# The first eight tiles by two chunk pairs, gather first and store last in a block's queue, and W1's first chunks loaded during the output projection

## The chip, the cores and the metric

The kernel runs on all 8 cores of one Trainium2 chip (two dies, cores 0 to 3 and 4 to 7), each with its own part of the output and no exchange between them. The metric is the device time of the slowest core in microseconds, the median over the runs.

## What is computed

One transformer layer in float32 on 8192 tokens of width 2048: `x + attention(layernorm(x))`, then `x + moe(layernorm(x))`.

```python
q = relu(proj(Wq)); k = relu(proj(Wk)); v = proj(Wv)      # 32 heads of 64
kv = einsum('bhsd,bhse->bhde', k, v)                      # linear attention, no softmax
out = einsum('bhsd,bhde->bhse', q, kv) / clip(q . sum(k), 1e-6)
x = x + out @ Wo + bo
...
scores = xf @ gate_w.T + gate_b + bias                    # 8 experts, top 2, softmax of the two
h = silu(xf @ w1[e].T + b1[e]);  y = h @ w2[e].T + b2[e]  # hidden width 1408
out = sum over the two experts of gate * y
```

## The kernel before

Each core owns 1024 tokens, but `kv` needs K and V of all 8192, and every core computes all of them. So the largest stage is the same on each core.

**K and V (from the start to about 2098 us).** The tokens lie transposed in 64 tiles `xt` of 128 tokens (1 MB each, float32); the core's own eight come first. Wk and Wv are cut into four column chunks each, c = 0 to 7 (even K, odd V), cast to bfloat16 while GpSimd's (POOL's) queue loads them, 2 MB in SBUF each. TensorE works in *steps*: step i is one tile by one chunk, 16 matmuls of 128x512 (L931). Four tiles by eight chunks are a group of 32 steps: the four tiles by chunk 0, then by chunk 1, and so on; 16 groups, 512 steps. After each pair of chunks `kv_products` (L887) adds k times v into PSUM. A tile passes: load by SP (`xt_slot`, two buffers), sum over the features on VectorE (`sum_x`, one reduce, L531, and five small operations that split the sum into three bfloat16 parts, L523 to L527), a matmul with ones (`sums`, L903), `mean_bc` by ScalarE (L761), subtraction by VectorE (L543), cast by ScalarE (`centred`, L775) into `xc_slot`, squares by ScalarE (`squared`, L781), their sum on VectorE (L548, and parts again), a matmul with ones (L908; for the own tiles also L913), square root, reciprocal. `sums_after` says after which step TensorE does which tile's mean and deviation: for (m, v) the mean of tile m and the deviation of tile v. ScalarE evacuates each step (L804 for K, L807 for V) and runs the same order of steps. VectorE does, tile by tile: reciprocal, subtraction, sum of the next tile, sum of squares. SP stores the own centred tiles to `xct` and waits for `sq_red` before it loads into a buffer. From step 32 on POOL issues 56 casts of the other weights to bfloat16 copies in DRAM (`wqb`, `wob`, `w1b`, `w2b`), paced by `pace()`, one per 7.5 steps.

**Query and output projection (to about 2247 us).** Wq and Wo from the copies; the residual rows `x1_tile` t = 0 to 7 lie in RM (t = 0, 1), in RW 0 to 16384 (t = 2 to 5) and further up. TensorE does tile t's four column blocks (L995), transposes and gates (L1007, L1019). SP stores `xn2` (normalised rows) and `out` (residual) of each tile; then, after the last, loads the first expert's W1 (`w1p`, three chunks), biases and W2 (`w2p`, three chunks). Routing then makes for each of 23 blocks of 128 rows the token indices and the expert, on VectorE.

**Expert blocks (to the end).** Block b: gather of 128 rows (`xg`), transposes (L1059), W1 in three chunks (`first`, L1076), bias, silu, transposes (L1088), W2 in three chunks (`second`, L1103), bias (L741), gate (L874), rows added to `out` in DRAM (`add_rows`, L482). A block without waits takes 20.5 us. The blocks are sorted by expert, and weights lie in one buffer only. POOL issues a load (L466) of every chunk for every block, as soon as the block before has used it; where the expert stays the same, the indices are out of range and nothing is moved, but the load is issued and waited for. In iteration b it issues, in order: b1 of b+1, W1 chunk 0 of b+1, b2 of b, W1 chunks 1 and 2 of b+1, gather of b+2, `add_rows(b-1)`, W2 chunks 0 to 2 of b+1.

## Time and profile before

| | us |
|---|---|
| runs | 2865.73, 2869.42, 2891.07 |
| median | 2869.42 |
| profiled run | 2879.26 |
| its span, slowest core (core 5) | 2877.6 |
| spans of the eight cores | 2860.4 to 2877.6 |
| TensorE, matmuls | 2606.4 busy (91%) |
| VectorE | 1056.8 (37%) |
| ScalarE | 790.5 (27%) |
| GpSimd | 313.2 (11%) |

All rows are of core 5, in us from the start of its span. Busy time is a sum over a whole program whose stages have different limits, so it is read by stretch. A row of the timeline gives the start, the duration, the engine, the line and the operation, with the number of instructions merged in it, and in brackets how long the engine stood idle before it and what released it. "Landing" is the time from a transfer's issue to its completion.

### The profile page before, as it was taken

Reading aid. Unit: us, or ns where it says so; the run is one execution under the profiler, and the core shown is the slowest. Engines: PE = TensorE matmul, PEld = TensorE weight load, DVE = VectorE, ACT = ScalarE, POOL = GpSimd, SP = SyncE. Lnnn points to the kernel's source line nnn. Section 1 sums busy time; section 2 is a strip of 40 time slices with the busy share of each in tenths; the row PEclk is TensorE's granted clock in tenths of the full one; section 3 lists DMA queues with packets and bytes.
Section 4 is the critical chain, followed back from the end, with each engine's and each line's share of the span. In section 5 each row is a group of like instructions: output and inputs, shape, how many; then the busy total and the mean of one; then the engine's idle time right before and its main releaser. Section 6 shows DMA issues by size and latency. Waiting matters only on the chain.

```text
span 2877.6 us, 35470 instructions; the slowest of 8 cores (2860.4 to 2877.6 us)
## 1 busy us (share of the span) xinstructions
PE 2606.4 (91%) x13737; PEld 1248.2 (43%) x13737; DVE 1056.8 (37%) x1437; ACT 790.5 (27%) x1074; POOL 313.2 (11%) x303
## 2 busy tenths in 40 slices
PE   1399999999999999999999999999999478887798
PEld 0144444444444444444444444444444234443344
DVE  4344344444444444344444344301345322222132
ACT  1133333333333333333333333312422111111111
POOL 1000000000000000000000000000030134444343
PEclk8599999999999999999999999999999699999899
DMA  9914877666776666766676763034142688899950
GB/s 181 174 46 79 125 110 118 117 103 96 118 109 111 115 104 97 117 100 113 115 112 96 116 98 80 15 117 161 59 154 101 209 219 224 233 274 283 272 97 11
DMA packets 57268, 372.72 MB, mean 130 GB/s; under 512 B 22128, under 2 KB 22400, under 8 KB 34192
## 3 DMA queue, kind: packets, MB, share of 16 engines
q0 software_dynamic: 36144, 243.51, 49.9%
q1 hardware_dynamic: 20960, 126.94, 12.5%
q8 instruction: 113, 1.85, 0.3%
q14 instruction: 51, 0.42, 0.1%
HBM read 647.27 MB, written 150.00 MB: 277 GB/s over the span
## 4 chain that ended last, share of the span: by engine, by line
PE 84%; DMA 11%; DVE 3%; issue 1%; ACT 1%; POOL 0%; DVEq 0%; POOLq 0%; SPq 0%; ACTq 0%
PE PS L931 61%; PE PS L1103 6%; PE PS L1076 5%; PE PS L955 4%; PE PS L995 4%; DMA RM<-b2b,RB 3%; DMA RM<-xt 3%; PE PS L887 2%; DMA RW<-w2b,RB 2%; DMA RW<-w1b,RB 1%; DMA RX<-w2b,RB 1%; DVE RM L548 1%; PE PS L1059 1%; DVE RM L531 0%; DMA RX<-xn,RB 0%
## 5 line engine op out<-in xcount | busy, mean ns | idle before, releaser
L931 PE MATMUL PS<-RW,RX 128*128 128x512 bf16 x8192 | 1792.7, 381 | 1.4 <-ACT RM L807 0.8
L931 PEld LDWEIGHTS PS<-RW,RX 128*128 128x128 bf16 x8192 | 800.3, 98 | 961.8 <-issue 19.0
L548 DVE TENSOR_REDUCE RM<-RM 128x128 f32<-128x2048 f32 x64 | 233.5, 3648 | 429.4 <-ACT RM L781 429.3
L804 ACT ACTIVATE RM<-PS,rstd 128x512 bf16<-128x512 f32 x256 | 175.8, 687 | 669.1 <-PE PS L931 669.1
L531 DVE TENSOR_REDUCE RM<-RM 128x128 f32<-128x2048 f32 x64 | 233.9, 3654 | 305.8 <-DMA RM<-xt 305.8
L807 ACT ACTIVATE RM<-PS,rstd 128x512 bf16<-128x512 f32 x256 | 175.9, 687 | 546.4 <-PE PS L931 546.4
L1103 PE MATMUL PS<-RW,RM 128*128 128x512 bf16 x736 | 179.6, 400 | 76.6 <-DMA RW<-w2b,RB 76.6
L1076 PE MATMUL PS<-RW,RX 128*128 128x512 bf16 (+1 forms) x1104 | 229.6, 365 | 8.5 <-DMA RW<-w1b,RB 7.5
L1076 PEld LDWEIGHTS PS<-RW,RX 128*128 128x128 bf16 x1104 | 107.2, 98 | 120.3 <-issue 15.6
L874 ACT ACTIVATE RM<-RM,RB 128x2048 f32<-128x2048 f32 x23 | 46.1, 2003 | 388.5 <-DVE RM L741 388.5
L543 DVE TENSOR_TENSOR RM<-RM 128x2048 f32<-128x2048 f32 x64 | 146.7, 2292 | 15.2 <-ACT RM L761 14.6
L1103 PEld LDWEIGHTS PS<-RW,RM 128*128 128x128 bf16 x736 | 72.9, 102 | 164.1 <-issue 95.7
L775 ACT CAST RX<-RM 128x1024 bf16<-128x1024 f32 x128 | 132.3, 1036 | 10.2 <-DVE RM L543 10.2
L781 ACT ACTIVATE RM<-RM 128x1024 f32<-128x1024 f32 x128 | 133.7, 1048 | 0.4
L995 PE MATMUL PS<-RW,RX 128*128 128x512 bf16 x512 | 114.0, 381 | 0.8 <-DVE RX L572 0.8
L955 PE MATMUL PS<-RW 128*128 128x512 bf16 x512 | 113.0, 379 | 0.0
L741 DVE TENSOR_TENSOR RM<-PS,RM 128x512 f32<-128x512 f32 x92 | 57.1, 683 | 141.8 <-PE PS L1103 93.5
L540 DVE RECIPROCAL rstd<-std 128x1 f32<-128x1 f32 x63 | 10.3, 164 | 259.3 <-ACT std L763 242.9
L714 DVE TENSOR_TENSOR RM<-PS,RM 128x512 f32<-128x512 f32 (+1 forms) x69 | 44.6, 646 | 131.4 <-PE PS L1076 131.4
L903 PE MATMUL PS<-RM,cb 128*128 128x128 bf16 x192 | 21.6, 222 | 73.9 <-DVE RM L527 73.9
L723 DVE COPY RM<-PS 128x512 bf16<-128x512 bf16 (+1 forms) x69 | 27.3, 396 | 158.1 <-PE PS L1088 158.1
L441 POOL DMA_DIRECT2D w1b<-w x24 | 12.2, 509 | 650.6 <-PE PS L931 650.6
(143 smaller groups left out, 1299.6 us busy)
## 6 DMA issues: line engine op xcount, KB each, us to landing
RM<-xt SPq DMA_DIRECT2D x64, 1024.0 KB, 11.2
w1b<-w POOLq DMA_DIRECT2D x16, 2048.0 KB, 22.3
w2b<-w POOLq DMA_DIRECT2D x16, 2048.0 KB, 22.1
w1b<-w POOLq DMA_DIRECT2D x8, 1536.0 KB, 16.7
w2b<-w POOLq DMA_DIRECT2D x8, 1536.0 KB, 16.9
RW<-wk POOLq DMA_DIRECT2D x4, 2048.0 KB, 67.9
RW<-wv POOLq DMA_DIRECT2D x4, 2048.0 KB, 81.4
wqb<-wq POOLq DMA_DIRECT2D x4, 2048.0 KB, 22.7
```

The lines of the kernel that those rows point to most:

```text
L531: step(E.reduce_sum(xsum, xt_slot(n).rearrange("p (dt k) -> p k dt", dt=NDT), axis=AX.X))
L543: E.tensor_tensor(xv, xv, mean_bc(n).unsqueeze(1).to_broadcast([128, NDT, 128]), ALU.subtract).then_inc(sub_done, 1)
L548: ins = E.reduce_sum(qsum, xt_slot(n).rearrange("p (dt k) -> p k dt", dt=NDT), axis=AX.X)
L775: E.copy(xc_slot(n)[:, 1024 * h:1024 * h + 1024], xt_slot(n)[:, 1024 * h:1024 * h + 1024]).then_inc(xc_rdy, 1)
L781: E.activation(sl, sl, AF.Square).then_inc(sq_done, 1)
L804: E.activation(k_slot(q, t), bank(bk), AF.Relu, scale=rstd[:, n:n + 1]).then_inc(bank_evac, 1)
L807: E.activation(v_slot(q, t).rearrange("p (a k) -> p a k", k=130)[:, :, 0:128], bank(bk).rearrange("p (a k) -> p a k", k=128), AF.Identity, ...
L931: ins = E.matmul(bank(bk), xc_slot(n)[:, 128 * dt:128 * dt + 128], wspace(c)[:, 512 * dt:512 * dt + 512], start=(dt == 0), stop=(dt == NDT ...
L955: ins = E.matmul(bank(o + c), wq_pair(p)[:, 128 * dt:128 * dt + 128], xcT(dt, c), start=(dt == 0), stop=(dt == NDT - 1))
L995: ins = E.matmul(bank(bk), attnT(p)[:, 128 * t:128 * t + 128], wo_pair(p)[:, 512 * c:512 * c + 512], start=(p == 0), stop=(p == NPAIR - 1))
L1076: ins = E.matmul(bank(c, z - a), xTb(b)[:, 128 * dt:128 * dt + 128], w1p[c][:, (z - a) * dt:(z - a) * dt + z - a], start=(dt == 0), stop=( ...
L1103: ins = E.matmul(bank(4 + c), hT[:, 128 * ht:128 * ht + 128], w2p[g][:, 2048 * (ht - h0) + 512 * c: 2048 * (ht - h0) + 512 * c + 512], sta ...
```

## The change

**Start.** The first eight tiles are worked through by pairs of chunks (`PASSES`): chunks 0 and 1 for tiles 0 to 3, chunks 2 and 3 for tiles 0 to 3, 0 and 1 for tiles 4 to 7, 2 and 3 for them, then 4 and 5, 6 and 7 for both fours, 64 steps as before. Tile 0's load is first in SP's queue, chunk 0's in POOL's. Tiles 2 to 5 get buffers of their own (in the place of chunks 6 and 7) and are loaded two by two: 2 and 3 once chunk 0 is in, 4 and 5 once chunk 1 is in; POOL issues chunk 1 after tiles 2 and 3 have landed and chunk 2 after tiles 4 and 5, chunks 6 and 7 after the squares of tiles 3 and 5 are summed. The means and deviations of these tiles use banks 3 to 5 and semaphores of their own; TensorE does the mean of tile n+1 and the deviation of tile n after steps 0 to 3, then the mean of tile 5 and the deviation of 4 after step 6, and so on after 9 and 12, and the deviation of 7 after 15. ScalarE casts and squares tiles 4 to 7 after it has evacuated steps 4, 7, 10, 13. The stores to `xct` come after the load of tile 9. Tiles 8 to 15 get new places in `sums_after`, as shown; from group 3 on they are the old ones.

**VectorE's sums.** Each reduce over 16 x 128 becomes additions: three of 512 elements, one of 256 and one of 128 for the tile, one each of 1024, 512, 256 and 128 for the squares.

**Casts.** `pace()` starts at step 84 with 7 steps between two, so the last is issued at step 469 instead of 444.

**Output projection.** `w1p[0]` and `w1p[1]` move to RW 0 to 16384, the place of the residual tiles 2 to 5, and are loaded when these are stored, after the stores of tiles 4 and 6. W2's second and third chunk are loaded after the first gather has landed.

**Blocks.** The gather of b+2 goes ahead of W1's chunk 0, `add_rows(b-1)` behind W2's three chunks; `ybuf` has three buffers.

```diff
     def xt_slot(n):
+        if 2 <= n < 6:
+            return RW[:].bitcast(F32)[:, 24576 + 2048 * (n - 2):24576 + 2048 * (n - 2) + 2048]
         return RM[:, 2048 * (n % 2):2048 * (n % 2) + 2048]
...
-    w1p = [RW[:, 16384:24576], RW[:, 24576:32768], RW[:, 40960:47104]]
+    w1p = [RW[:, 0:8192], RW[:, 8192:16384], RW[:, 40960:47104]]
...
     def ybuf(b):
-        return RM[:, 2048 * (b % 2):2048 * (b % 2) + 2048]
+        if b % 3 == 2:
+            return RW[:].bitcast(F32)[:, 8192:10240]
+        return RM[:, 2048 * (b % 3):2048 * (b % 3) + 2048]
...
+    FIRST = 8
+    PASSES = []
+    for q, (j, n0) in enumerate([(0, 0), (1, 0), (0, 4), (1, 4), (2, 0), (2, 4), (3, 0), (3, 4)]):
+        PASSES += [(2 * j, n0, q), (2 * j + 1, n0, q)]
+    for g in range(2, NG):
+        PASSES += [(c, 4 * g, 4 * g + c // 2) for c in range(8)]
...
+    sums_after = {48: (8, None), 50: (9, None), 57: (None, 8), 59: (10, None), 61: (None, 9),
+                  63: (11, None), 64: (None, 10), 66: (None, 11), 70: (12, None), 76: (13, 12), 82: (14, 13), 88: (15, 14)}
...
+            at = {8: (52, 53, 54, 55), 9: (54, 55, 56, 57), 10: (61, 62, 62, 63),
+                  11: (64, 64, 65, 65)}.get(m, (i + 2, i + 3, i + 4, i + 5))
+            for h in range(2):
+                centred_at.setdefault(at[h], []).append((m, h))
+                squared_at.setdefault(at[2 + h], []).append((m, h))
...
+        E.dma_start(out=xt_slot(0), in_=xt[0]).then_inc(xt_in[0], 16)
         E.dma_start(out=cb[:], in_=cbf).then_inc(const_in, 16)
...
+        E.dma_start(out=xt_slot(1), in_=xt[1]).then_inc(xt_in[1], 16)
+        E.dma_start(out=gbb[:, 0:NE], in_=gate_b.to_broadcast([128, NE])).then_inc(bias_in, 16)
+        E.dma_start(out=gbb[:, NE:2 * NE], in_=bias_e.to_broadcast([128, NE])).then_inc(bias_in, 16)
+        for h in range(2):
+            E.wait_ge(w_in[h], 16)
+            for n in range(2 + 2 * h, 4 + 2 * h):
+                E.dma_start(out=xt_slot(n), in_=xt[n]).then_inc(xt_first[n - 2], 16)
+        for n in range(6, NKT):
+            E.wait_ge(sq_red, n - 5 if n < 8 else n - 1)
             E.dma_start(out=xt_slot(n), in_=xt[n]).then_inc(xt_in[n % 2], 16)
+            if n == FIRST + 1:
+                for k in range(NTT):
+                    E.wait_ge(xc_rdy, 2 * k + 2)
+                    E.dma_start(out=xct[k], in_=xc_slot(k)).then_inc(xct_out, 16)
...
-        for t in range(NTT - 1):
+        for t in range(NTT):
             E.wait_ge(ln2_nat, t + 1)
             E.dma_start(out=xn2[128 * t:128 * t + 128, :], in_=xn2_t(t)).then_inc(xn2_out[t % 2], 16)
-            E.dma_start(out=out[128 * t:128 * t + 128, :], in_=x1_tile(t)).then_inc(out_head if t < 2 else out_init, 16)
+            E.dma_start(out=out[128 * t:128 * t + 128, :], in_=x1_tile(t)
+                        ).then_inc(out_init[t // 2], 16)
+            if t == 4:
+                E.wait_ge(out_init[1], 32)
+                E.dma_start(out=w1p[0], in_=w1b[0][0:128, :]).then_inc(we_first[0], 16)
+            if t == 6:
+                E.wait_ge(out_init[2], 32)
+                E.dma_start(out=w1p[1], in_=w1b[1][0:128, :]).then_inc(we_first[1], 16)
+                E.wait_ge(bb_cast, 32)
+                E.wait_ge(xb_rdy, NTT)
+                E.dma_start(out=b1_bc(0), in_=b1b[0:1, :].to_broadcast([128, FF])
+                            ).then_inc(b_first, 16)
+                E.dma_start(out=b2_bc, in_=b2b[0:1, :].to_broadcast([128, D])).then_inc(b_first, 16)
         E.wait_ge(wo_mm, 4 * NTT)
-        E.dma_start(out=w1p[0], in_=w1b[0][0:128, :]).then_inc(we_first[0], 16)
...
-        E.dma_start(out=w1p[1], in_=w1b[1][0:128, :]).then_inc(we_first[1], 16)
...
         for i in range(3):
+            if i == 1:
+                E.wait_ge(xg_in[0], 16)
             E.dma_start(out=w2p[i], in_=w2b[i][0:128, :]).then_inc(we_first[3 + i], 16)
-        E.dma_start(out=out[128 * t:128 * t + 128, :], in_=x1_tile(t)).then_inc(out_init, 16)
...
-        E.memset(v_all, 1.0).then_inc(vones, 1)
-        for c in range(8):
+        def load_chunk(c):
             w = wk if c % 2 == 0 else wv
             E.dma_start(out=wspace(c), in_=w[c // 2]).then_inc(w_in[c], 16)
+
+        load_chunk(0)
+        E.memset(v_all, 1.0).then_inc(vones, 1)
+        for n in range(2):
+            E.wait_ge(xt_first[n], 16)
+        load_chunk(1)
+        for n in range(2, 4):
+            E.wait_ge(xt_first[n], 16)
+        for c in range(2, 8):
+            if c >= 6:
+                E.wait_ge(sq_red, 4 if c == 6 else 6)
+            load_chunk(c)
...
         def pace():
-            E.wait_ge(proj_mm, 32 + (15 * m) // 2)
+            E.wait_ge(proj_mm, 84 + 7 * m)
...
+            if b + 2 < NB:
+                E.wait_ge(xT_mm, 2 * b + 2)
+                gather(b + 2)
+            if b + 1 < NB:
                 E.wait_ge(w1_mm, 3 * b + 1)
                 load(w1p[0], w1b[0], widx, b + 1, last_row, we_in[0])
             if b >= 1:
                 for c in range(1, 3):
                     E.wait_ge(w1_mm, 3 * b + c + 1)
                     load(w1p[c], w1b[c], widx, b + 1, last_row, we_in[c])
-            if b + 2 < NB:
-                E.wait_ge(xT_mm, 2 * b + 2)
-                gather(b + 2)
-            if b >= 1:
-                add_rows(b - 1)
-            if b + 1 < NB:
                 for g in range(3):
                     E.wait_ge(w2_mm, 3 * b + g + 1)
                     load(w2p[g], w2b[g], widx, b + 1, last_row, we_in[3 + g])
+            if b >= 1:
+                add_rows(b - 1)
         add_rows(NB - 1)
 
...
+            xt_wait(E, n)
+            x4 = xt_slot(n)
+            step(E.tensor_tensor(xhalf, x4[:, 0:512], x4[:, 512:1024], ALU.add))
+            step(E.tensor_tensor(xhalf, xhalf, x4[:, 1024:1536], ALU.add))
+            step(E.tensor_tensor(xhalf, xhalf, x4[:, 1536:2048], ALU.add))
+            step(E.tensor_tensor(xhalf[:, 0:256], xhalf[:, 0:256], xhalf[:, 256:512], ALU.add))
+            step(E.tensor_tensor(xsum, xhalf[:, 0:128], xhalf[:, 128:256], ALU.add))
+            in_parts(xsum, n, xpart, xpart_rdy)
+
+        def sum_squares(n):
+            E.wait_ge(sq_done, 2 * n + 2)
+            sq = xt_slot(n)
+            for k in (1024, 512, 256):
+                step(E.tensor_tensor(sq[:, 0:k], sq[:, 0:k], sq[:, k:2 * k], ALU.add))
+            E.tensor_tensor(qsum, sq[:, 0:128], sq[:, 128:256], ALU.add).then_inc(sq_red, 1)
+            E.wait_ge(sq_red, n + 1)
+            in_parts(qsum, n, qpart, qpart_rdy)
...
-            if b >= 2:
-                E.wait_ge(y_out, 16 * (b - 1))
+            if b >= 3:
+                E.wait_ge(y_out, 16 * (b - 2))
...
+        def first_tile(n):
+            for h in range(2):
+                centred(n, h)
+            for h in range(2):
+                squared(n, h)
+
+        mean_out(0)
+        for n in range(4):
+            first_tile(n)
+            mean_out(n + 1)
+            dev_out(n)
+            project_out(n)
+        for i in range(4, NI):
+            project_out(i)
+            if i in (6, 9, 12):
+                mean_out(i // 3 + 3)
+                dev_out(i // 3 + 2)
+            if i == 15:
+                dev_out(7)
+            if i in (4, 7, 10, 13):
+                first_tile((i - 4) // 3 + 4)
             if i in sums_after:
                 m, v = sums_after[i]
                 sums_out(m, v)
...
+            for m, h in centred_at.get(i, ()):
+                centred(m, h)
+            for m, h in squared_at.get(i, ()):
+                squared(m, h)
...
             ins.then_inc(proj_mm, 1)
-            if c % 2 == 0 and t == 0 and i > 0:
-                kv_products(i // 8 - 1)
+            if i < 4:
+                mean_first(i + 1)
+                dev_first(i)
+            if i in (6, 9, 12):
+                mean_first(i // 3 + 3)
+                dev_first(i // 3 + 2)
+            if i == 15:
+                dev_first(7)
+            if i % 4 == 0 and i > 0 and PASSES[i // 4 - 1][0] % 2 == 1:
+                kv_products(PASSES[i // 4 - 1][2])
```

## Rows read from the trace of the kernel before

**Rows 1.** By stretch: us, busy time (instructions) of PE to POOL, clock, DMA, GB/s.
```profile
0.00:140.00 140.00, 26.11 (x103) 10.85 (x104) 53.05 (x63) 22.09 (x33) 9.74 (x16) 0.71 0.94 182
...
371.00:2098.00 1727.00, 1725.89 (x8916) 818.23 (x8914) 666.45 (x761) 569.02 (x803) 35.00 (x53) 1.00 0.60 104
...
2281.00:2751.00 470.00, 376.42 (x2055) 185.01 (x2055) 115.75 (x207) 64.22 (x70) 179.29 (x170) 0.91 0.89 243
```

**Rows 2.** What TensorE waited for: us in total, times, longest.
```profile
PE PS L1103 <- DMA RW<-w2b,RB: 76.6, 9, 11.9
...
PE PS L908 <- DVE RM L527: 46.7, 6, 25.6
PE PS L1059 <- DMA RX<-xn,RB: 17.1, 1, 17.1
```

**Rows 3.** Timeline of the first 40 us: start, us, engine and line.
```profile
11.89 3.58 DVE L531 TENSOR_REDUCE RM<-RM 128x128 f32<-128x2048 f32 x1 [2.49 <-DMA RM<-xt]
...
15.90 0.29 DVE L524 TENSOR_TENSOR RM<-RM 128x128 f32<-128x128 f32 x1
...
19.62 2.29 DVE L543 TENSOR_TENSOR RM<-RM 128x2048 f32<-128x2048 f32 x1 [2.38 <-ACT RM L761]
...
38.70 5.35 PE L931 MATMUL PS<-RW,RX 128*128 128x512 bf16 x16
```

**Rows 4.** Issue of chunk 0, then landings: chunks of Wk, tiles until 260 us.
```profile
4.75 0.74 POOL L419 DMA_DIRECT2D RW<-wk  x1
...
DMA to landing us min/median/max: 22.9/67.9/112.3
...
DMA to landing us min/median/max: 5.0/7.8/24.1
```

**Rows 5.** V's evacuations until 380 us (last is step 63's); TensorE's steady steps.
```profile
L807 ACT ACTIVATE RM<-PS,rstd x32: 687/687/688, 143.2 to 370.3; 128x512 bf16<-128x512 f32 x32
...
317.06 27.79 PE L931 MATMUL PS<-RW,RX 128*128 128x512 bf16 x128
...
345.86 27.79 PE L931 MATMUL PS<-RW,RX 128*128 128x512 bf16 x128
```

**Rows 6.** Timeline from 166 to 174 us, around the sum after step 11.
```profile
166.53 1.05 ACT L781 ACTIVATE RM<-RM 128x1024 f32<-128x1024 f32 x1
...
173.23 0.22 PE L908 MATMUL PS<-cb,RM 128*128 128x1 bf16 x3 [3.77 <-DVE RM L527]
...
173.59 19.98 PE L931 MATMUL PS<-RW,RX 128*128 128x512 bf16 x80
```

**Rows 7.** Chain of waits: the first gather; then a gather alone, landing.
```profile
2264.61 13.75 DMA RX<-xn,RB
...
DMA to landing us min/median/max: 4.4/4.4/4.4
```

**Rows 8.** GpSimd's issues from 2397 to 2411 us: gather, store, W1 of next block.
```profile
2397.66 0.99 POOL L460 DMA_INDIRECT RX<-xn,RB  x1 [0.27 <-issue]
2398.92 1.62 POOL L482 DMA_INDIRECT out<-RM,RB  x1 [0.27 <-issue]
...
2410.63 0.99 POOL L466 DMA_INDIRECT RW<-w1b,RB  x1 [1.19 <-PE PS L1076]
```

**Rows 9.** From issue to landing of these three, in this order.
```profile
DMA to landing us min/median/max: 19.2/19.2/19.2
...
DMA to landing us min/median/max: 22.9/22.9/22.9
...
DMA to landing us min/median/max: 28.4/28.4/28.4
```

**Rows 10.** TensorE at two new experts: W2's first chunk, next block's W1, last change.
```profile
2428.73 4.98 PE L1103 MATMUL PS<-RW,RM 128*128 128x512 bf16 x16 [10.59 <-DMA RW<-w2b,RB]
...
2440.80 7.07 PE L1076 MATMUL PS<-RW,RX 128*128 128x512 bf16 x32
...
2728.06 5.50 PE L1103 MATMUL PS<-RW,RM 128*128 128x512 bf16 x16 [8.63 <-DMA RW<-w2b,RB]
```

More of the change, by code:

```diff
@@ L250, in build_nc @@
     xt_in = [sem("xt_in%d" % i) for i in range(2)]
+    xt_first = [sem("xt_first%d" % i) for i in range(4)]
     xct_out = sem("xct_out")
@@ L257, in build_nc @@
     xn2_out = [sem("xn2_out%d" % i) for i in range(2)]
-    out_head = sem("out_head")
-    out_init = sem("out_init")
+    out_init = [sem("out_init%d" % i) for i in range(NTT // 2)]
     we_in = [sem("we_in%d" % i) for i in range(6)]
@@ L477, in add_rows @@
             if b == 0:
-                E.wait_ge(out_head, 16 * 2)
-                E.wait_ge(out_init, 16 * (NTT - 2))
+                for i in range(NTT // 2):
+                    E.wait_ge(out_init[i], 32)
             else:
@@ L781, in squared, with project_out @@
             E.activation(sl, sl, AF.Square).then_inc(sq_done, 1)
[L783 removed]
+        E.wait_ge(const_in, 32)
         E.wait_ge(vones, 1)
[L785 to L795 removed]
+        def project_out(i):
+            c, n, q = place_of(i)
             bk = 6 + uses[0] % 2
@@ L812, in scalar_program @@
                 sums_out(m, v)
-                if m is not None and i < 4:
-                    for h in range(2):
-                        centred(m, h)
-                    for h in range(2):
-                        squared(m, h)
-            for d, part in ((2, centred), (3, centred), (4, squared), (5, squared)):
-                m = sums_after[i - d][0] if i - d >= 4 and i - d in sums_after else None
-                if m is not None:
-                    part(m, d % 2)
+            for m, h in centred_at.get(i, ()):
+                centred(m, h)
+            for m, h in squared_at.get(i, ()):
+                squared(m, h)
         def q_out(p):
```

225 lines of the change are left out of this document (134 added, 91 removed).

## Prediction

> **What bounds the kernel now.** I read the busy time by stretch first. From 371 to 2098 us TensorE is busy 1725.9 of 1727 us [rows 1]: nothing done beside it there can be felt. In the first 140 us it is busy 26 us at a mean granted clock of 0.71, with the DMA engines busy 94% of the time; from 2281 to 2751 us it is busy 376 of 470 us [rows 1]. So the time to win lies in the start, at the seam before the expert blocks, and in the blocks. TensorE's waits name the releasers [rows 2]: W2's chunks from DRAM (76.6 us in 9 waits), VectorE's last parts of a sum of squares (46.7 us in 6), and one wait of 17.1 us for the first gather.
>
> **Start, first data.** The sum of tile 0 starts at 11.89 and its subtraction at 19.62 [rows 3], 7.7 us later. Tile 0's load moves from fourth after the small ones to first and now shares nothing with them, so it lands near 8; it is not what decides. Chunk 0 took 22.9 us to land from an issue at 4.75 [rows 4]; issued at 1.2, ahead of the memset, it lands near 24.1, and tile 1, which shared the engines with it and came with it (VectorE took it up at 27.56), the same. A tile takes 5.0 us when alone, 24.1 beside chunks [rows 4]; tiles 2 to 5 now go alone, so they are early. Tiles 6 and 7 share with chunk 2, at worst 24 us each after about 50, so 98 for the second, which is just when it is wanted.
>
> **VectorE's beat.** A float32 tensor_tensor takes 0.29 us at 128 elements and 2.29 at 2048 [rows 3]: 1.04 ns an element and 0.16 fixed. No row shows 256, 512 or 1024; by the line between these two they are 0.42, 0.69 and 1.22 (bounds: 0.29 and 2.29). The new sum over 16 rows is 3 x 0.69 + 0.42 + 0.29 and five gaps of 0.1, 3.3 in place of 3.6 [rows 3], with 1.7 for the three parts 5.0. The sum of squares is 1.22 + 0.69 + 0.42 + 0.29 and gaps, with the parts 4.8. With the subtraction (2.4) and the reciprocal (0.2) a tile takes 12.4 us. Tile 1's sum is ready at 29.1, tile 0's squares at 33.9, so the subtractions end at 36.4 (tile 1), 61.2 (tile 3) and 73.6 (tile 4). ScalarE casts 2.1 later, and step 3 (tile 3 by chunk 0) runs from 63.3 to 68.9: the first steps are at 1.2 GHz, 5.35 us for 16 matmuls [rows 3] where the steady ones need 27.79 / 8 = 3.47 [rows 5]. Step 4 waits for tile 3's squares (61.2 + 0.3 + 5.0 + 4.8) and starts at 72. Before, step 3 ran at 134.3. Chunk 1, issued only once tiles 2 and 3 are in (about 32), lands near 47; chunks 2 and 3 near 76 and 90. Steps 8 and 12 want them at about 92 and 107: the casts are hidden, and cost what they are late from there on.
>
> **Steps 4 to 15.** Here three engines wait for each other. ScalarE centres and squares tile 4 only after it has evacuated step 4 (its program order), 0.7 + 4 passes of 1.04 [rows 5, 6]; only then can VectorE sum the squares (4.8), and TensorE wants that sum after step 6. So three steps cost 3.47 + 4.8 + 4.8 + 0.6 = 13.7 us with a wait of 1.3 to 2.4 in them, or 15.6 where the first step is at the low clock. Four groups from 72 end at 127 to 134.6, and step 16 may add 2.6 for a low clock: 127 to 137; I take 134, half of the groups slow.
>
> **Steps 16 to 63.** 48 steps at 28.8 us per 8, key-value products and sums among them (317.06 to 345.86) [rows 5]: 172.8. The sums after steps 50 and 59 come before VectorE is ready by 1.3 and 1.5: tile 10's load starts when tile 9's slot partner is squared and takes 5.0. Step 63 ends at 134 + 172.8 + 2.8 = 309.6, where it ended at 370.3 [rows 5]: -60.7.
>
> **What is given back after step 63.** The wait is the one of [rows 6]: the last square ends at 167.58, its sum and parts are ready at 173.1, TensorE has waited 3.77 us, and its next 80 matmuls take 19.98 where five steps are 17.35: 2.6 more for the clock. Sums after steps 76, 82 and 88 stand again six steps behind the tile's mean, with the last squares in the step before: 5.5 is now 4.9, so waits of 3.1, 3.1 and, with key-value products (1.0) before it, 2.2. After step 64: squares end 2.1 after step 63, plus 4.8, less 4.7 of TensorE's work, 2.2. After step 66: tile 12's load (5.0 to 5.9) starts only when tile 10 is summed and VectorE sums tile 12 first, so 6.8 (at least 4.1, if the load is no matter). Together 17.4; the three long ones bring 2.6 of clock each and the two of 2.2 half of one, 9.2 in all. Before there was no such wait after step 63. The start is worth -60.7 + 26.6 = **-34** (bounds -25 to -47: 127 or 137 for step 15, 4.1 or 6.8, clock after none or all of the waits).
>
> **Nothing for.** The later weight casts (first at step 84, last at 469 of 512, each 7 steps, 25.2 us, against about 22 us of transfer as the page shows): hidden behind 43 steps, and only if they ran past step 488 would they meet the loads of Wq. VectorE's shorter sums in steady state: TensorE is full there [rows 1]. W1's first two chunks in the output projection: TensorE's wait at block 0 is for the gather, not for W1 [rows 2]; the two loads stand in SP's queue behind stores that landed a tile before. The third y buffer: a wait for a store by DMA is not among the large ones.
>
> **The seam.** The gather took 13.75 us [rows 7], behind W1, W2 and a store of 10 MB on SP's queue. Now only W2's first chunk is ahead, issued 20 us before; the rest waits for the gather. A gather on an idle queue landed in 4.4 [rows 7]. That is **-9.3** (bounds: -6 if it meets the end of W2's chunk, -11 for the 2 us of the best). W2's second chunk then lands about 12 us after the gather, TensorE wants it 19 after.
>
> **The blocks.** At a new expert W2's first chunk is the last thing waited for. The gather before it landed at 2397.66 + 19.2 = 2416.9, the store of rows at 2398.92 + 22.9 = 2421.8, W2's chunk let TensorE go at 2428.73 after 10.59 us, and the following block's W1 load landed at 2410.63 + 28.4 = 2439.0 [rows 8 to 10]. That last load moves nothing (its rows are out of range), yet it took 28 us: it stood in line. All of POOL's transfers land in order of issue. So a store costs 5.0 of the queue. Moved behind the three W2 chunks it lets them land 5.0 earlier, but it now stands in front of the next block's W1 load, without which TensorE can't begin that block: 2439.0, less 5.0 for the store that left its line ahead of W2, plus 5.0 for the one that is now behind W2, plus 0.2 to 2.0 for the gather that is now ahead too: 2439.2 to 2441, against a start at 2440.80 [rows 10]. The 5.0 are paid back at once. What remains is that one idle time of 10.6 us is cut in two (about 5 and 4 us), and the second puts a step of the next block at the low clock, 2.6. Eight experts make seven changes; the four up to the last, at 2728.06 [rows 10], come two blocks (some 56 us) after the one before, with the queue full throughout, and there that is covered; in three it is not: 3 x 2.6, less 2 for the blocks where W1's line was shorter: **+6** (bounds -3 and +12). A page of the Trainium skill, DMA: Bandwidth & Descriptors (Queues, rings and completion order), speaks against this part too: on each DMA engine descriptors are consumed in ring order. By that rule the store can't be taken off the path, only moved on it; were it wrong, seven times 5.0 would be won. The landings above agree with it.
>
> **Sum.** -34 - 9.3 + 6 = -37 us. Against the profiled run's own span, 2877.6 - 37 = 2840 us; that run lies 9.8 us above the median of the three, so against the median 2869.4 - 37 = **2832 us**, its own range 2813 to 2852. One per cent, about what a measurement of this kernel can tell from no change, is 28.7 us, so the line is at 2841.
>
> **Rivals.** (A) *The queue order pays.* If the next block's empty load did not wait for the store, each of seven changes would give 5.0: -35 in place of +6, 2791 us. For it: the largest wait is on W2. Against: an empty load took 28.4 us [rows 9]. (B) *The start stays at 1.2 GHz.* With waits in every third step, steps 4 to 15 may run wholly at the low clock: three steps are 3 x 6.9 + 1 = 21.7 in place of about 14.7, four times, +28: 2860. For it: mean clock 0.71 in the first 140 us [rows 1]. Against: after the wait of 3.77 it was back within a step and a half [rows 6]. (C) *The store turns against the blocks, slower than before.* If W2 lands no earlier (the engines being full, 89% [rows 1]) and each change of expert pays store, gather and clock, 5.0 + 2.0 + 2.6 = 9.6, seven times 67 in place of 6: 2893. It decides from 6.2 us per change on. Against: W2's place in line is before the store. (D) *The reordered start brings little because of DMA*: were chunk 1 or 2 later than step 4 or 8, the path would be as before, 2869 - 9 + 6 = 2866; slack of 16 and more us speaks against it.
>
> **Chances.** Forecast 0.67, A 0.14, B 0.11, C 0.05, D 0.03. Forecast's own range puts about 0.47 below 2841; with A faster is 0.61, slower is C, 0.05, the rest, 0.34, is within one per cent. Range 2795 to 2861: takes in half of A and all but the end of B.
>
> **What the profile after would show.** Step 3 at 63, step 15 done near 134, step 63 near 310, and TensorE waits of 2 to 7 us for VectorE's parts after steps 64, 66, 76, 82, 88, followed by steps at 1.2 GHz; at the seam a gather of 4 to 5 us; at a new expert a wait for W2 of 5 to 6 in place of 11 and a new one of 3 to 6 for W1 at the block after. I am wrong if the last is missing (A), or if the clock row of the first 150 us stays at half (B).

## The result, and the profile after

The changed kernel takes 0.9931 of the time before (95% interval 0.9908 to 0.9954). The medians of all 20 runs of each are 2854.49 and 2870.94 us; in some of them one die ran at a lower granted clock, and without these the means are 2853.9 (15 runs) and 2873.7 us (17 runs), 19.8 less. Forecast were 2832 us (-37), with a range of 2795 to 2861. The sign and the place of the gain came as forecast, but it is little over half of the size: the blocks gave back far more than forecast.

A table of stages, from the traces of both kernels (core 7, the slowest, for after, and core 5 for before, where no mean is named):

| | before | after | difference | forecast |
|---|---|---|---|---|
| key-value products behind step 96 | 488.71 | 451.32 | -37.4 | -34 |
| the same, mean of 8 cores | 486.5 | 449.9 | -36.6 | -34 |
| first matmul of W1 in block 0 | 2281.41 | 2234.86 | -46.6 | -43.3 |
| the same, mean of 8 cores | 2279.0 | 2234.2 | -44.8, so the seam -8.2 | -43.3, the seam -9.3 |
| block 0's W1 to the last block's W1, mean of 8 cores | 558.0 | 574.4 | **+16.4** | +6 |

The two traces lie 29.1 us apart (2877.6 and 2848.5), the timed runs 19.8: the profiled run of the kernel before was longer than most, above all in the blocks (more on this at run 2).

By stretch, core 7, the columns as in [rows 1]; the second row ends where K and V do, the third is the blocks:

```profile
0.00:140.00 140.00, 81.43 (x401) 36.94 (x402) 86.21 (x179) 50.41 (x75) 9.82 (x16) 0.91 0.94 195
308.00:2061.00 1753.00, 1734.11 (x8924) 820.57 (x8925) 583.68 (x1151) 574.44 (x810) 37.45 (x58) 1.00 0.63 108
2234.00:2718.00 484.00, 403.67 (x2046) 192.12 (x2047) 115.87 (x206) 65.39 (x70) 179.12 (x170) 0.87 0.87 241
```

In the first 140 us TensorE is busy 81 us in place of 26, at a mean granted clock of 0.91 in place of 0.71, with the DMA engines as busy as before (0.94). The 0.87 of the blocks is core 7's own: cores 6 and 7 were at 0.79 and 0.77 from 2600 to 2718 us, while cores 0 to 4 had 0.92 or 0.93 over the blocks, where the same cores had 0.92 to 0.94 in the kernel before. So the loss in the blocks is not read from the clock, but from what TensorE waited for (in all, times, longest):

```profile
PE PS L1233 <- DMA RW<-w1b,RB: 54.3, 11, 9.0
...
PE PS L1260 <- DMA RW<-w2b,RB: 20.4, 10, 3.9
PE PS L1063 <- DVE RM L587: 16.6, 5, 6.7
PE PS L1043 <- DVE RM L587: 15.6, 8, 2.9
...
PE PS L1216 <- DMA RX<-xn,RB: 7.7, 1, 7.7
```

L1233 is W1 (L1076 before), L1260 is W2 (L1103), L1063 the late sums of squares (L908), L1043 those of the first eight tiles, L1216 the transposes behind the first gather. The wait for W2 of [rows 2] went from 76.6 to 20.4 us, and one for W1 took its place: 54.3 us in all (61.8 on core 5), where the same view of the kernel before, core 5, has

```profile
PE PS L1076 <- DMA RW<-w1b,RB: 7.5, 8, 2.1
```

The gather's went from 17.1 to 7.7.

The start, TensorE's timeline with steps 3 and 4, and the sum ahead of step 16:

```profile
66.70 5.35 PE L1080 MATMUL PS<-RW,RX 128*128 128x512 bf16 x16 [5.02 <-ACT RX L897]
71.89 0.33 PE L1034 MATMUL PS<-RM,cb 128*128 128x128 bf16 x3
73.81 0.21 PE L1043 MATMUL PS<-cb,RM 128*128 128x1 bf16 x3 [1.59 <-DVE RM L587]
...
74.05 10.52 PE L1080 MATMUL PS<-RW,RX 128*128 128x512 bf16 x48
84.41 0.33 PE L1034 MATMUL PS<-RM,cb 128*128 128x128 bf16 x3
87.51 0.22 PE L1043 MATMUL PS<-cb,RM 128*128 128x1 bf16 x3 [2.77 <-DVE RM L587]
...
130.18 0.21 PE L1043 MATMUL PS<-cb,RM 128*128 128x1 bf16 x3 [2.93 <-DVE RM L587]
```

Step 3 begins at 1.2 GHz (granted clock 0.50 from 66.7 to 69.7 us) and ends at 2.4 GHz (1.00 from 70.7 on), which together makes its 5.35 us; step 4 and the two behind it run at 2.4 GHz (10.52 for 48 matmuls, 3.5 for 16). So 5.35 us is not the time of a step wholly at 1.2 GHz; by twice the steady 3.47 that would be 6.9. And the waits behind step 63, from the same view:

```profile
308.25 3.61 PE L1080 MATMUL PS<-RW,RX 128*128 128x512 bf16 x16 [0.82 <-ACT RM L921]
311.70 1.10 PE L1021 MATMUL PS<-RM 128*128 128x129 bf16 x16
314.19 0.21 PE L1063 MATMUL PS<-cb,RM 128*128 128x1 bf16 x3 [1.39 <-DVE RM L587]
...
328.19 0.22 PE L1063 MATMUL PS<-cb,RM 128*128 128x1 bf16 x3 [6.71 <-DVE RM L587]
328.43 16.26 PE L1080 MATMUL PS<-RW,RX 128*128 128x512 bf16 x64
...
370.79 0.22 PE L1063 MATMUL PS<-cb,RM 128*128 128x1 bf16 x3 [3.14 <-DVE RM L587]
370.92 15.50 PE L1080 MATMUL PS<-RW,RX 128*128 128x512 bf16 x64
```

Four steps at full clock are 13.97 us; behind the wait of 6.71 they took 16.26, behind that of 3.14 15.50. Behind the next wait, 3.15, six steps took 22.57 where 20.88 is usual.

**A new expert.** Now the blocks, at one change of expert on core 5, whose last block of the old expert starts at 2336.5. TensorE's timeline from the change on:

```profile
2362.19 5.68 PE L1233 MATMUL PS<-RW,RX 128*128 128x512 bf16 x16 [5.02 <-DMA RW<-w1b,RB]
2368.63 3.61 PE L1233 MATMUL PS<-RW,RX 128*128 128x512 bf16 x16 [0.76 <-DMA RW<-w1b,RB]
...
2379.55 5.30 PE L1260 MATMUL PS<-RW,RM 128*128 128x512 bf16 x16 [3.52 <-DMA RW<-w2b,RB]
...
2391.49 2.75 PE L1260 MATMUL PS<-RX,RM 128*128 128x512 bf16 x12 [2.13 <-DMA RX<-w2b,RB]
2399.55 1.01 PE L1233 MATMUL PS<-RW,RX 128*128 128x512 bf16 x2 [5.31 <-DMA RW<-w1b,RB]
```

(The last row is cut off at the end of the view; its 16 matmuls took 5.77 us.) The new expert's first block begins with a wait for its real W1, which the forecast had not. GpSimd's issues ahead of that W1, from its timeline:

```profile
2338.68 1.61 POOL L542 DMA_INDIRECT out<-RW,RB  x1 [0.27 <-issue]
2340.57 1.04 POOL L526 DMA_INDIRECT RM<-b1b,RB  x1 [0.27 <-issue]
2341.88 1.00 POOL L520 DMA_INDIRECT RX<-xn,RB  x1 [0.27 <-issue]
2343.15 0.99 POOL L526 DMA_INDIRECT RW<-w1b,RB  x1 [0.27 <-issue]
```

From issue to landing, the rows of this store and of the gather behind it:

```profile
DMA to landing us min/median/max: 9.8/9.8/9.8
...
DMA to landing us min/median/max: 13.2/13.2/13.2
```

So the store, with nothing of size ahead of it (the W2 load before it moved nothing and landed in 2.1 us), lands at 2348.5, the gather at 2355.1, and the real W1, which stands behind both, lets TensorE go only at 2362.19. It is the store of the iteration before, "last in the line", and thereby first in the line of this one. It also takes its turn in GpSimd's issuing: W1's load goes out 6.7 us after its block's start (2336.5), where with the old order of the queue it goes out 4.4 us after (2338.49 for a block from 2334.11, in the first run below). A second store follows behind the real W2, issued at 2359.20:

```profile
DMA to landing us min/median/max: 36.9/36.9/36.9
```

It lands at 2396.1, 5.0 behind W2's third chunk (2391.1), then the gather behind it at 2399.1, and TensorE begins the next block at 2399.55. This second wait for W1, 5.31, is the one that was forecast.

### The profile page after: what moved, and what is told of

It reads as the page before. It is cut to its first block, busy times and chain, and to the rows that moved or that the text cites. A ratio compares the mean times of both kernels' runs of the same rounds, so it can differ in the third digit from the quotient of the medians.

```text
span 2848.5 us, 36582 instructions; the slowest of 8 cores (2830.7 to 2848.5 us)
## 1 busy us (share of the span) xinstructions
PE 2642.2 (93%) x13737; PEld 1257.0 (44%) x13737; DVE 936.8 (33%) x1885; ACT 792.6 (28%) x1074; POOL 313.2 (11%) x303
## 4 chain that ended last, share of the span: by engine, by line
PE 83%; DMA 9%; DVE 4%; issue 2%; ACT 1%; POOL 1%; DVEq 0%; POOLq 0%; SPq 0%; ACTq 0%
PE PS L1080 60%; DMA RW<-w1b,RB 7%; PE PS L1233 6%; PE PS L1260 5%; PE PS L1112 4%; PE PS L1152 4%; PE PS L1021 2%; DVE RM L604 1%; DMA cf<-cf 1%; PE PS L1216 1%; DMA RM<-xt 0%; POOL out L542 0%; PE PS L1245 0%; PE PS L1057 0%; PE PS L1164 0%
## 5 line engine op out<-in xcount | busy, mean ns | idle before, releaser
L1233 PE MATMUL PS<-RW,RX 128*128 128x512 bf16 (+1 forms) x1104 | 254.9, 392 | 55.4 <-DMA RW<-w1b,RB 54.3
L604 DVE TENSOR_TENSOR RM<-RM 128x1024 f32<-128x1024 f32 x180 | 140.5, 781 | 439.4 <-ACT RM L903 424.9
L1260 PE MATMUL PS<-RW,RM 128*128 128x512 bf16 x736 | 182.4, 405 | 20.4 <-DMA RW<-w2b,RB 20.4
L1233 PEld LDWEIGHTS PS<-RW,RX 128*128 128x128 bf16 x1104 | 113.1, 104 | 186.7 <-issue 106.2
L611 DVE TENSOR_TENSOR RM<-RM 128x2048 f32<-128x2048 f32 x60 | 137.5, 2292 | 142.1 <-ACT RM L886 128.4
L903 ACT ACTIVATE RM<-RM 128x1024 f32<-128x1024 f32 x120 | 125.3, 1048 | 0.5
L897 ACT CAST RX<-RM 128x1024 bf16<-128x1024 f32 x120 | 124.0, 1037 | 4.3 <-DVE RM L611 4.3
L1260 PEld LDWEIGHTS PS<-RW,RM 128*128 128x128 bf16 x736 | 73.5, 103 | 109.2 <-issue 56.2
L593 DVE TENSOR_TENSOR RM<-RM 128x512 f32<-128x512 f32 x60 | 41.3, 688 | 224.5 <-DMA RM<-xt 224.4
L1005 ACT ACTIVATE RM<-RM,RB 128x2048 f32<-128x2048 f32 x16 | 32.1, 2003 | 250.1 <-DVE RM L852 250.1
L852 DVE TENSOR_TENSOR RM<-PS,RM 128x512 f32<-128x512 f32 x64 | 39.7, 682 | 122.2 <-PE PS L1260 66.8
L526 POOL DMA_INDIRECT RW<-w1b,RB x66 | 65.3, 990 | 114.6 <-PE PS L1233 97.1
L505 POOL DMA_DIRECT2D w2b<-w x24 | 12.2, 510 | 592.0 <-PE PS L1080 592.0
```

The source lines that it names most:

```text
L526: E.indirect_dma_start(out=dst, out_offset=None, in_=table, in_offset=bass.IndirectOffsetOnAxis(ap=ix[:, b:b + 1], axis=0), bounds_check=b ...
L604: step(E.tensor_tensor(sq[:, 0:k], sq[:, 0:k], sq[:, k:2 * k], ALU.add))
L611: E.tensor_tensor(xv, xv, mean_bc(n).unsqueeze(1).to_broadcast([128, NDT, 128]), ALU.subtract).then_inc(sub_done, 1)
L897: E.copy(xc_slot(n)[:, 1024 * h:1024 * h + 1024], xt_slot(n)[:, 1024 * h:1024 * h + 1024]).then_inc(xc_rdy, 1)
L903: E.activation(sl, sl, AF.Square).then_inc(sq_done, 1)
L1233: ins = E.matmul(bank(c, z - a), xTb(b)[:, 128 * dt:128 * dt + 128], w1p[c][:, (z - a) * dt:(z - a) * dt + z - a], start=(dt == 0), stop=( ...
```

## The experiments

In all of them, *the stretch* over the blocks is the time from TensorE's first W1 matmul of block 0 to that of the last block, mean over eight cores. The expectations of runs 1, 3 and 4 count it to a point 9.6 us later in the last block: their 584.0 and 567.6 are 574.4 (the changed kernel) and 558.0 (the kernel before) in the measure used here. Each stretch is read from one profiled execution; four versions with the same order in the blocks (runs 4, 7, 8, 9) have 550.0, 552.1, 553.4 and 552.7, which shows how far such readings scatter.

**1. The old order in the changed kernel.** Gather behind W1's three chunks, store behind the gather and ahead of W2's three:

```diff
-            if b + 2 < NB:
-                E.wait_ge(xT_mm, 2 * b + 2)
-                gather(b + 2)
...
+            if b + 2 < NB:
+                E.wait_ge(xT_mm, 2 * b + 2)
+                gather(b + 2)
+            if b >= 1:
+                add_rows(b - 1)
...
-            if b >= 1:
-                add_rows(b - 1)
```

> The changed kernel with the queue order of the kernel before in the blocks: the gather behind W1's chunks, the store ahead of W2's chunks; start, seam and third y buffer as changed. Theory 1 (the new order costs the blocks the +16.4 us that the traces of the changed kernel show, since the store at the end of a block's line stands ahead of the W1 chunk that the next expert needs): the stretch from the first W1 matmuls of block 0 to those of the last block goes back from a mean over cores of 584.0 to about 567.6 us, the first W2 wait of a new expert is 9 to 11 us again, and the time is 2871 - 37 - 9 = 2825 by the traces (ratio to the kernel before 0.984), or 2851 - 16 = 2835 (0.987) by the timed gain of the changed kernel. Rival A (the new order pays 35 us and something else lost time): the stretch grows to over 600 us, ratio above 1.00. Rival E (the order is indifferent, the 16.4 us come from other things such as the third buffer or the transfers' places in memory): ratio stays at 0.993 and the stretch at 584.

Measured: ratio 0.9857 (0.9818 to 0.9896), against 0.9931 with the new order. The stretch is 551.2 us (574.4 with the new order), 23.2 less; the timed runs, by the mean over cores, are 2817.0 and 2840.2, also 23.2 apart. The same change of expert on core 5:

```profile
2354.62 7.07 PE L1234 MATMUL PS<-RW,RX 128*128 128x512 bf16 x32
...
2376.53 5.14 PE L1261 MATMUL PS<-RW,RM 128*128 128x512 bf16 x16 [11.79 <-DMA RW<-w2b,RB]
...
2387.03 2.75 PE L1261 MATMUL PS<-RX,RM 128*128 128x512 bf16 x12 [0.68 <-DMA RX<-w2b,RB]
2389.62 1.67 PE L1234 MATMUL PS<-RW,RX 128*128 128x512 bf16 x7
```

One wait of 11.8 us and one of 0.7, and the next block starts at once. From the start of the old expert's last block it is 42.4 us to W2 (2334.11 to 2376.53), and it is 43.1 with the new order (2336.5 to 2379.55): **W2 landed no earlier**, since the store that had left W2's line stands at the head of the line in which W2 is. To the start of the block behind the change it is 55.5 us here, 63.05 with the new order. That is 7.5 us at this change, and the first W1 of that next block then began at 1.2 GHz (granted clock 0.50 for the first 4 us): one block later the difference is 9.5.

**2. The new order in the kernel before**, with a third y buffer and the old start. The same edit the other way round.

> The kernel before with only the new queue order of the blocks (gather ahead of W1, store last) and the third y buffer that it needs. Theory 1: the stretch from block 0 to the last block grows by 16 us over the kernel before, ratio 1.0055, TensorE's waits for W1 rise from nothing to over 40 us in all and those for W2 fall from 77 to about 20. Rival A (the order pays): ratio 0.988. Rival E (order indifferent): 1.000. If the cost shows only together with the new start, it is about 1.000 too while undoing it in the changed kernel gives 0.987.

Measured: ratio 1.0064 (1.0046 to 1.0082); mean over cores of the timed runs 2882.0 against 2859.4, +22.6 us; stretch 575.6. Its waits on core 5, against 76.6 and 7.5 of [rows 2] and the same view of before:

```profile
PE PS L1080 <- DMA RW<-w1b,RB: 59.4, 14, 8.3
PE PS L912 <- DVE RM L529: 45.6, 6, 24.5
PE PS L1107 <- DMA RW<-w2b,RB: 26.0, 11, 3.7
```

The two runs give the same size from both sides, 23.2 and 22.6, so it is the order, not the start or the third buffer. It is more than the 16.4 of the two profiles; the profiled run of before was itself a long one in the blocks (its cores 5 to 7 took 564 to 566 us, the others 550 to 557; run 1, with the same order, took 551.2). Rival A is out: with it these two signs would be the other way round.

**3 and 4. One of the two moves alone.** The gather back, the store last; and the gather first, the store back ahead of W2.

> The changed kernel with the gather alone put back behind W1's chunks; the store stays last. Theory 1 (a store of 5 us of the queue ahead of the real W1 chunk is the cost, the gather is 0.2 to 2.0 each): the stretch over the blocks is 578 to 584 us, ratio 0.991 to 0.993; W1 waits still 35 us and more. Rival (the gather is the cost: it moves the 2 us transfer ahead of W1 in all 7 changes and lets the queue idle until its wait is met): the stretch goes back to about 570, ratio 0.988.

> The changed kernel with the store alone put back ahead of W2's chunks; the gather stays first. Theory 1: most of the 16.4 us come back, the stretch over the blocks is 568 to 572 us, ratio 0.986 to 0.989, W2's waits are again above 60 us in all and W1's below 15. Rival (the gather is the cost): the stretch stays at 580 to 584 us, ratio 0.992 to 0.993.

| | gather old | gather first |
|---|---|---|
| store ahead of W2 | 551.2, ratio 0.9857 | 550.0, ratio 0.9832 (0.9811 to 0.9853) |
| store last | 567.6, ratio 0.9932 (0.9898 to 0.9965) | 574.4, ratio 0.9931 |

By these stretches the store costs 16.4 where the gather is in its old place and 24.4 where it is first. The gather first costs nothing by itself (-1.2). Behind a store it costs 6.8 by the profiles and 5.2 by the timed means (2835.0 and 2840.2), but the two ratios are equal, so that this part isn't clear of noise. Run 3 fell where theory 1 had it (567.6 for 568.4 to 574.4, in the measure used here). Run 4 gave back more than theory 1 had: 550.0 for 558.4 to 562.4, ratio 0.983 for at least 0.986, with waits for W2 of 57.9 us on core 5 (forecast above 60) and for W1 of 9.7. Once the store is out of W1's line, no cost of the gather's place is seen.

**5. The store behind W1's first chunk**, gather first:

```diff
                 load(w1p[0], w1b[0], widx, b + 1, last_row, we_in[0])
+            if b >= 1:
+                add_rows(b - 1)
```

> The changed kernel with the store of a block moved from the end of the line to right behind the load of W1's first chunk (gather, W1's first chunk, store, W1's second and third, W2's three). Theory 1 (what costs is a store that stands ahead of W1's first chunk, in its issue on POOL and in the queue, at the change of an expert and again at the block behind it): the stretch from the first W1 matmul of block 0 to that of block 22 is 548 to 556 us where the changed kernel has 574.4 and the one with the store ahead of W2 550.0; ratio 0.982 to 0.986. Rival S (a store anywhere ahead of W1 pays, since W1's second chunk is wanted 3.6 us behind the first): W1's waits stay at 35 us and more in all, the stretch is 560 to 575, ratio 0.989 to 0.993.

Measured: 0.99 (0.9884 to 0.9917), stretch 560.5, waits for W1 on core 5 46.8 us in 15. Theory 1 as I had worded it (a store ahead of W1's *first* chunk) is too narrow: rival S has it. W1's second chunk is wanted 3.6 us behind the first, so a store between the two is still ahead of something that TensorE wants at once; at core 5's change of expert the first chunk starts without a wait, and the second has it:

```profile
2372.06 6.43 PE L1233 MATMUL PS<-RW,RX 128*128 128x512 bf16 x16 [5.81 <-DMA RW<-w1b,RB]
```

Behind the third (run 4) it costs nothing more than in the old order.

**6. The same order without the transfer.** Each store is replaced by a copy of 128 x 16 elements to a scratch tensor; the expert rows are not added to the output.

```diff
-            E.indirect_dma_start(
-                out=out, out_offset=bass.IndirectOffsetOnAxis(ap=idx[:, b:b + 1], axis=0),
-                in_=ybuf(b), in_offset=None, bounds_check=last_tok, oob_is_err=False,
-                compute_op=ALU.add).then_inc(y_out, 16)
+            E.dma_start(out=y_part, in_=ybuf(b)[:, 0:16]).then_inc(y_out, 16)
```

> The changed kernel, in which each block's store with accumulation of 128 rows by 2048 float32 is replaced, in the same place of POOL's line and with the same waits, by a plain copy of 128 rows by 16 elements to a scratch tensor; the rows of the expert blocks are so never added to the output. Theory 1 (the transfer of the store, 5 us of the queue by the rows before and 9.8 from issue to landing where it ran alone, is what costs): the waits for W1 fall from 54 us (slowest core) below 20, and the stretch over the blocks from 574 to 530 to 545 us, below the 551 us of the old order since the stores are gone too. Rival P (POOL's own time to issue store and gather ahead of W1, 1.9 and 1.3 us, is what costs; W1's first load is issued 6.7 us after its block's start in place of 4.4): the stretch stays at 560 us or more.

Measured: stretch 495.8 us, below the range of theory 1; waits on core 5:

```profile
PE PS L1258 <- DMA RW<-w2b,RB: 21.8, 10, 3.6
...
PE PS L1231 <- DMA RW<-w1b,RB: 12.1, 10, 2.5
```

It is the transfer in the main. The copy's issue is shorter too, 0.60 us for 1.62, but 1.0 us in each of 23 blocks could not make up 78.6. The stores are worth 78.6 us in the new order (574.4 less 495.8) and, taken against the same run, 55.4 in the old: 11.2 and 7.9 per change of expert. The 5.0 of the forecast, from the gap between the landings of gather and store in [rows 9], is the cost of one store in a full queue; between the old expert's last block and the block behind the change more than one stands in the way (2338.68 and 2359.20 above).

**7. The seam half undone**, on the version of run 4: W2's second and third chunk no longer wait for the first gather.

```diff
         for i in range(3):
-            if i == 1:
-                E.wait_ge(xg_in[0], 16)
             E.dma_start(out=w2p[i], in_=w2b[i][0:128, :]).then_inc(we_first[3 + i], 16)
```

> The version with the store ahead of W2's chunks, in which the first loads of W2's second and third chunks no longer wait for the first gather (the seam half undone; W1's first two chunks stay early). Theory G (the gather was slow because W1, W2 and a store were issued ahead of it, and W2 is the part that is left): TensorE's wait for the first gather is 12 to 17 us in place of 8.2, the first W1 matmul of block 0 comes 4 to 9 us later, ratio to the kernel before 0.985 to 0.987 in place of 0.983. Rival W (early W1 alone freed the queue, W2 being 20 us ahead of the gather and through by then): the wait stays at 8 us and the ratio at 0.983.

Measured: ratio 0.9866 (0.9846 to 0.9886); the wait for the gather is 12.1 us on core 5:

```profile
PE PS L1215 <- DMA RX<-xn,RB: 12.1, 1, 12.1
```

It is 11.7 to 13.2 on the eight cores, 12.4 in the mean, where run 4 has 7.7 to 8.2, mean 7.9. The first W1 comes at 2237.9 (mean of cores) in place of 2234.8, only 3.1 later, but the start of this run was 1.4 us quicker; counted from step 96 on, it is 4.5 later, as the wait says. So holding W2 back is worth 4.5 us, about half of what the seam gave, and theory G holds at its lower end. The other half, about 4, is left for the early W1, which was not run alone.

**8. VectorE's additions undone**, on the version of run 4: one reduce per tile and one per tile of squares again.

```diff
-            step(E.tensor_tensor(xhalf, x4[:, 0:512], x4[:, 512:1024], ALU.add))
...
-            step(E.tensor_tensor(xsum, xhalf[:, 0:128], xhalf[:, 128:256], ALU.add))
+            step(E.reduce_sum(xsum, xt_slot(n).rearrange("p (dt k) -> p k dt", dt=NDT), axis=AX.X))
```

> The version with the store ahead of W2's chunks, in which VectorE's sums over a tile and over its squares are one reduce each again, as in the kernel before. A reduce took 3.58 us there, the five additions of a tile take 3.30 and the four of its squares 3.0 to 3.2. Theory 1 (the beat of VectorE sets steps 3 to 15 and the waits after steps 64 to 88): step 3 comes 2 to 3 us later, step 16 5 to 7 us later, and each of the five waits of 1.4 to 7.1 us is 0.5 to 0.9 longer: 8 to 11 us in all, ratio 0.986 to 0.988. Rival D (the loads of the first tiles and chunks set the beat, VectorE has slack): step 16 comes within 1 us of where it was (126 to 130) and the ratio stays at 0.983 to 0.984.

Measured: 0.9912 (0.9897 to 0.9926) in place of 0.9832; the first W1 comes at 2251.8, 17.0 us later. TensorE's timeline on core 5 at steps 3 and 16:

```profile
69.92 5.38 PE L1073 MATMUL PS<-RW,RX 128*128 128x512 bf16 x16 [4.85 <-ACT RX L890]
...
137.46 0.21 PE L1036 MATMUL PS<-cb,RM 128*128 128x1 bf16 x3 [3.61 <-DVE RM L588]
```

In run 4 these stand at 65.57 and 128.99: 4.4 and 8.5 us earlier. A reduce took 3.6 us here, the five additions end 3.2 and the four of the squares 2.95 after their start, so a tile costs about 1.1 more, and step 16 stands behind eight tiles' sums. By step 63 it is 11.0 us and by step 96 15.2 (465.99 against 450.75), more than I expected; each of the five waits behind step 63 grew by 0.7 to 1.0. So VectorE's beat sets the start, and 17 of the 44 us won ahead of the blocks are those few tenths of a microsecond per operation.

**9. The sums behind step 63, one step later**, on the version of run 4:

```diff
-  63: (11, None), 64: (None, 10), 66: (None, 11), 70: (12, None), 76: (13, 12), 82: (14, 13), 88: (15, 14)}
+  63: (11, None), 65: (None, 10), 66: (None, 11), 70: (12, None), 76: (13, None), 77: (None, 12),
+  82: (14, None), 83: (None, 13), 88: (15, None), 89: (None, 14)}
...
-        sum_x(12)
         sum_squares(11)
+        sum_x(12)
```

> The version with the store ahead of W2's chunks, with the last parts of five sums of squares asked of TensorE one step later (tile 10's after step 65 in place of 64, tiles 12 to 14 after steps 77, 83 and 89 in place of 76, 82 and 88, apart from the sums of the tiles' means), and VectorE summing tile 11's squares ahead of tile 12's rows. Theory 1 (the five waits of 1.4, 7.1, 3.1, 3.1 and 2.2 us after steps 64 to 88 are given back from the start's gain, with the low clock behind them): four waits go to nothing, the long one to about 4, the low clock of the step behind three of them goes too (16.0 and 15.4 us for four steps become 14.0), less three times 1.0 for a sum in a turn of its own: 10 to 14 us less, ratio 0.978 to 0.980. Rival L (VectorE or the loads of the tiles are the bound there, so that the waits move on to the next sum): the ratio stays at 0.982 to 0.984.

Measured: 0.9818 (0.9798 to 0.9838), mean over cores of the timed runs 2805.4 in place of 2814.0. Around the longest wait and the one after it:

```profile
320.39 3.61 PE L1082 MATMUL PS<-RW,RX 128*128 128x512 bf16 x16 [3.02 <-ACT std L890]
327.26 0.21 PE L1065 MATMUL PS<-cb,RM 128*128 128x1 bf16 x3 [3.26 <-DVE RM L589]
327.50 13.97 PE L1082 MATMUL PS<-RW,RX 128*128 128x512 bf16 x64
...
368.71 0.22 PE L1065 MATMUL PS<-cb,RM 128*128 128x1 bf16 x3
369.85 10.52 PE L1082 MATMUL PS<-RW,RX 128*128 128x512 bf16 x48 [0.93 <-ACT std L890]
```

The waits of 3.1 are gone, and so is the low clock: 64 matmuls take 13.97 again. But the longest wait was only cut in two (3.02 and 3.26, together as long as the 5.97 of run 4 on this core; ScalarE's square root is wanted by the very next step), and each sum in a turn of its own costs a wait of 0.93 for that square root. Step 96's sums come at 442.16 in place of 450.75, 8.6 us. The ratio lies between the two theories' numbers and its interval overlaps that of run 4; the means and the trace put it 8.6 ahead. Its ratio is the lowest of all the versions with the whole computation: 1.8% below the kernel before and 1.1% below the changed one.

## Why the prediction was right, and where it was wrong

**First data and VectorE's beat: right in size.** Forecast for an addition of 1024, 512 and 256 elements were 1.22, 0.69 and 0.42 us, from a line between two rows of 128 and 2048; the trace has 1.225, 0.693 and 0.425. Tile 1's sum was ready at 31.3 for 29.1, and from there a tile took 12.3 to 12.5 us of VectorE for 12.4. So step 3 came at 66.7 where 63.3 was forecast, and step 4 at 74.05 for 72. Run 8 shows that this chain, and not a load, set these times. One reading of the forecast was wrong: 5.35 us for 16 matmuls is a step that only begins at 1.2 GHz, as the rows above show. It changed the sum by little, as one step alone is timed by it.

**Steps 4 to 15: right, the clock better than taken.** Step 16 was forecast at 134 (127 to 137), half of the groups at the low clock, and began at 130.4. The waits of 1.3 to 2.4 were 1.9 to 2.9. Of the four groups one lost 1.4 us to the clock. Rival B, a start at 1.2 GHz throughout, is out: 10.52 us for the 48 matmuls of the first group.

**Steps 16 to 63: right.** Step 63 ended at 307.1 (the mean of tile 11, asked for right behind it, starts there; step 64 follows at 308.25), forecast 309.6, before 370.3. The two waits on the way were 0.86 and 1.28.

**Given back behind step 63: right in place, a little too dear.** Forecast: 2.2, 6.8, 3.1, 3.1, 2.2 us after steps 64, 66, 76, 82, 88. Measured: 1.4, 6.7, 3.1, 3.2, 2.2. The clock was taken at 9.2 in all; the rows give 2.3, 1.5 and 1.7 behind the three long waits, against the 2.6 each that [rows 6] suggested, and nothing behind the first and the last. The start came out at -37.4 (-36.6 by the means) for -34. Run 9 shows that the cause was the order of the sums and that it can be had back in part.

**The seam: nearly right.** -8.2 by the means for -9.3, inside its bounds. The forecast explained it by what no longer stands ahead of the gather, W1 and W2 together; run 7 gives W2's part as 4.5, and that of W1 is what is left.

**The blocks: wrong, and this is the step that failed.** Forecast were +6, "3 x 2.6, less 2 for the blocks where W1's line was shorter", with bounds of -3 and +12; it is +23 (+16 by the two profiles), outside these bounds. That the total of 2854 us lies in the range of 2795 to 2861 all the same is luck as far as this step goes: the range was drawn wide, to take in half of rival A and most of B, and the start gave 3 us more than forecast. Three things in the step were wrong. *First*, that the store "moved behind the three W2 chunks" lets them land 5.0 earlier. In a loop the end of one line is the head of the next: store b-1 then stands ahead of W1 and all six chunks of the next line, W2's too. W2 landed 43.1 us after its block's start, in place of 42.4. The line to which the step gave 2 us back was longer, not shorter. *Second*, only the empty W1 load was followed behind the store, not the real one an iteration earlier; its wait of 5.0 at 2362.19 is the new loss. *Third*, the cost of a change was taken as a loss of clock alone, 2.6: at the change shown it is 7.5, and 9.5 with the low clock behind it. The cost is where the old expert has three blocks, and the queue was empty at the start of the new line (a load that moved nothing landed in 2.1 us). Against run 1, counted over the three blocks from the start of the old expert's last one on, two such changes on core 5 give 9.5 and 9.7 us of the 18.3 by which its stretch is longer; three on core 3 give 3.9, 8.2 and 7.7 of 20.0, and four on core 0 4.2, 1.9, 10.6 and 7.3 of 20.0. Those behind two blocks come to nothing or less in sum. So the count of changes that pay was about right and the price was not. The page DMA: Bandwidth & Descriptors of the Trainium skill (section Queues, rings and completion order) says that on each DMA engine descriptors are consumed in ring order. The traces agree: every landing read came in order of issue, 2348.5 for the store and 2355.1 for the gather behind it. Followed one iteration further back, the order of these landings puts the store ahead of the real W1.

**Rivals.** A (the order pays 35) fell with runs 1 and 2. C (the store turns against the blocks) had both signs right, W2 no earlier and changes that pay for the store; its reason, full engines, is not the one read here, which is the place in line. It put 9.6 on each of seven changes; the two dearest on core 5 paid that, the rest far less, and the total stayed at a third of its 67. D fell with step 3, and with run 8. The gain ahead of the blocks, -43.3 forecast, is -44.8 by the traces and -42.4 by the timed means of run 1 (2817.0 against 2859.4), which has it alone: the miss of 17 us in the total is the blocks' term, +6 for +23.

## What to carry to other kernels

In a loop that feeds one ordered queue, moving a transfer to the end of an iteration moves it to the head of the next: write the queue down as one endless line, mark the loads that move real bytes, and count what stands ahead of each of them, one iteration back as well. Put a store behind the last load of the group whose members are wanted at once, not between them (run 5) or ahead of them. Where one engine's chain sets a start, about 1 us per tile in its operations is worth more than the sum over the tiles at the start, for the waits behind it grow with it (run 8: 17 us).

## What the runs showed that I had not expected

A store with accumulation of 128 rows by 2048 float32 with nothing of size ahead of it took 9.8 us from issue to landing (8.5 to 10.6 in three others), where 5.0 was read as its share of a full queue from [rows 9]. Taken out of the blocks, the stores gave 78.6 us (run 6).

In four of the profiled executions a pair of neighbouring cores has a lower granted clock for a stretch, without the other cores: cores 6 and 7 in the blocks of the changed kernel, and in the start cores 0 and 1 in runs 1 and 9 and cores 2 and 3 in run 6. Run 1's core 0, then its core 2, from 60 to 250 us:

```profile
60.00:250.00 190.00, 177.19 (x771) 78.43 (x787) 51.79 (x108) 51.34 (x79) 4.72 (x9) 0.83 0.53 114
```

```profile
60.00:250.00 190.00, 174.55 (x897) 82.31 (x898) 54.45 (x110) 55.86 (x85) 2.59 (x5) 0.98 0.47 99
```

At a granted clock of 0.83 core 0 did 771 matmuls in the 190 us in which core 2 did 897 at 0.98; from 80 to 220 us it stood at 0.81, and 16 matmuls of 128x512 took 4.38 us there, where 3.62 is the usual: neither of the two levels. Core 0 entered the blocks some 20 us behind the others for it. As the time is that of the slowest core, this can take part of a gain; what sets it off, and whether the fuller start does, was not tried and stays open.
